# Tail of a fused decoder layer: three pieces of the first half's gate products made by GpSimd

## What was changed

Pieces 3, 4 and 5 of the first half (rows 6, 5 and 4; five `tensor_tensor` products) are made by GpSimd, in the order 5, 4, 3, under a semaphore of their own. They stand in GpSimd's queue behind the first `power(1, ...)` and ahead of the second. VectorE no longer makes them, and TensorE adds the first half's pieces in the order 0, 1, 2, 5, 4, 3.

```diff
-        tail_rows = [sem("tail_rows0"), sem("tail_rows1")]
+        tail_rows, pool_rows = [sem("tail_rows0"), sem("tail_rows1")], sem("pool_rows")
...
-        def gate_rows(p, piece):
+        def gate_rows(eng, p, piece):
...                                   # nc.vector.tensor_tensor -> eng.tensor_tensor throughout
             def tail(g):
                 products("tail", g, 3)
-                for k in (1, 2):
-                    for s in range(2):
-                        power(k, g - 1, s)
+                power(1, g - 1, 0)
+                pool.wait_ge(tail_ln2_read, 1)
+                pool.wait_ge(tail_conv_read, CH - LATE)
+                for piece in (5, 4, 3):
+                    gate_rows(nc.gpsimd, 0, piece).then_inc(pool_rows, 1)
+                power(1, g - 1, 1)
+                power(2, g - 1, 0)
+                power(2, g - 1, 1)
                 pool.wait_ge(ln_ready[2], 2 * g)
...
-                        gate_rows(p, piece).then_inc(tail_rows[p], 1)
+                        gate_rows(nc.vector, p, piece).then_inc(tail_rows[p], 1)
...
                 gates(0, (2,))
                 ln_normalise(1, g - 1, x2, 1)
-                gates(0, (3, 4, 5))
                 gates(1, (0, 1, 2, 3, 4, 5))
...
                     for piece in pieces:
-                        pe.wait_ge(tail_rows[p], piece + 1)
-                        last = sum_rows(p, ROWS[piece], o, piece == 0, piece == 5)
-                    if piece == 5:
+                        if p == 0 and piece > 2:
+                            pe.wait_ge(pool_rows, 6 - piece)
+                        else:
+                            pe.wait_ge(tail_rows[p], piece + 1)
+                        last = sum_rows(p, ROWS[piece], o, piece == 0, piece == pieces[-1] and len(pieces) > 3)
+                    if len(pieces) > 3:
                         last.then_inc(tail_sum, 1)
...
-                sums(0, (2, 3, 4, 5), bank_v)
+                sums(0, (2, 5, 4, 3), bank_v)
                 sums(1, (0, 1, 2, 3, 4, 5), bank_x)
```

More of the change, by code:

```diff
@@ L260, in gate_rows @@
                                  [list(q.ap[0]), [WRAP, 2 * KC * CH], [1, 2], [1, CI]])
-                return nc.vector.tensor_tensor(o[:, :, 2 * piece:2 * piece + 2],
+                return eng.tensor_tensor(o[:, :, 2 * piece:2 * piece + 2],
                                                pc[:, :, 16 * piece:16 * piece + 16].rearrange("p n (s j) -> p n s j", j=CI),
@@ L265, in gate_rows @@
                 r = piece - 1
-                nc.vector.tensor_tensor(o[:, :, CI - r, 0:r], pc[:, :, DIAG[CI - r]:DIAG[CI - r] + r],
+                eng.tensor_tensor(o[:, :, CI - r, 0:r], pc[:, :, DIAG[CI - r]:DIAG[CI - r] + r],
                                         q[:, :, CI - r:CI], ALU.mult)
-                return nc.vector.tensor_tensor(o[:, :, CI - r, r:CI], pc[:, :, DIAG[r]:DIAG[r] + CI - r],
+                return eng.tensor_tensor(o[:, :, CI - r, r:CI], pc[:, :, DIAG[r]:DIAG[r] + CI - r],
                                                q[:, :, 0:CI - r], ALU.mult)
@@ L271, in gate_rows @@
             twice = bass.AP(half.tensor, half.offset, [list(half.ap[0]), list(half.ap[1]), [0, 2], [1, 4]])
-            return nc.vector.tensor_tensor(o[:, :, 4].rearrange("p n (r j) -> p n r j", r=2), twice,
+            return eng.tensor_tensor(o[:, :, 4].rearrange("p n (r j) -> p n r j", r=2), twice,
                                            q[:, :, 4:12].rearrange("p n (r j) -> p n r j", r=2), ALU.mult)
```

## The computation

```python
x = x + attention(layernorm(x), w_qkv, w_o)                 # 16 heads of 128
x = x + mixing(ctx, ctx, layernorm(x), ssm_kernel, D)       # below
x = x + linear(layernorm(x), sign(w) * mean|w|, bias)

def mixing(k, v, q, kernel, D, head_dim=8):
    kv  = einsum('bhil,bhjl->bijhl', k, v)                  # 8x8 products of a head
    out = causal_convolution(kv, kernel) + kv * D           # along l, by FFT in the reference
    return einsum('bijhl,bhil->bjhl', out, q)               # gate by q, sum over i
```

## The kernel as it stood

| | before |
|---|---|
| median of 3 executions | 557.8 us |
| profiled execution | 557.7 us, span 555.9 us |
| TensorE matmul busy | 545.8 us (98%) |
| VectorE busy | 385.8 us (69%) |
| ScalarE busy | 326.4 us (59%) |
| GpSimd busy | 135.4 us (24%) |
| granted TensorE clock | 9 or more tenths in all 40 slices of the span |

### One profiled run, no edit

One profiled execution on the slowest core, in us unless ns is written; L12 is line 12 of the kernel. 1 busy time (PEld: TensorE's weight loads), 2 busy tenths in 40 slices (PEclk: granted clock), 3 DMA queues, 4 the chain that ended last, 5 costly groups with the idle time before them and its releaser, 6 DMA issues.

```text
span 555.9 us, 9826 instructions
## 1 busy us (share of the span) xinstructions
PE 545.8 (98%) x3463; PEld 489.8 (88%) x3463; DVE 385.8 (69%) x726; ACT 326.4 (59%) x955; POOL 135.4 (24%) x201
## 2 busy tenths in 40 slices
PE   8999999999999999999999999999999999999895
PEld 6888888889888888899988888899898889999895
DVE  5588666663768987645576898665466799663784
ACT  3777776665566656556566665646657665646500
POOL 4433395341000005323010003523000001632012
PEclk9999999999999999999999999999999999999999
DMA  7898473213212322124221232214122224142001
GB/s 249 285 348 331 148 222 116 77 39 114 62 54 76 114 77 77 39 86 143 76 75 47 69 115 77 75 40 152 40 75 77 77 58 138 37 146 81 2 1 38
DMA packets 46545, 57.70 MB, mean 104 GB/s; under 512 B 3456, under 2 KB 31520, under 8 KB 46368
## 3 DMA queue, kind: packets, MB, share of 16 engines
q1 hardware_dynamic: 46496, 57.07, 32.0%
HBM read 46.55 MB, written 12.61 MB: 106 GB/s over the span
## 4 chain that ended last, share of the span: by engine, by line
PE 93%; DVE 4%; issue 1%; ACT 1%; POOL 1%; DVEq 0%; POOLq 0%; ACTq 0%
PE bank_s L1071 10%; PE bank_q L1002 5%; PE bank_q L1000 5%; PE bank_v L1002 5%; PE bank_v L1000 5%; PE bank_q L1001 5%; PE bank_o L1000 5%; PE bank_v L1001 5%; PE bank_o L1002 5%; PE bank_o L1001 5%; PE bank_k L1000 5%; PE bank_k L1002 5%; PE bank_k L1001 5%; PE bank_x L1149 3%; PE bank_c L1080 3%; PE bank_c L1082 3%
## 5 line engine op out<-in xcount | busy, mean ns | idle before, releaser
L449 POOL TENSOR_TENSOR shared<-ctx_T 128x256 f32<-128x256 f32 (+7 forms) x128 | 67.4, 561 | 230.5 <-DVE ln L770 161.7
L543 ACT ACTIVATE probs<-bank_s,neg_max 128x128 f32<-128x128 f32 x256 | 90.7, 369 | 53.3 <-DVE neg_max L715 53.2
L739 DVE TENSOR_TENSOR v_sb<-bank_c,v_sb 128x512 f32<-128x512 f32 x64 | 44.2, 690 | 61.2 <-PE bank_c L1082 60.0
L731 DVE TENSOR_TENSOR probs_lo<-probs,probs_hi 128x512 fp32r<-128x512 f32 x64 | 51.1, 798 | 36.7 <-ACT probs_hi L551 36.6
L1000 PE MATMUL bank_o<-wo_hi,vals_hi 128*128 128x256 f32 x252 | 71.1, 282 | 0.5 <-DVE vals_lo L743 0.5
L1002 PE MATMUL bank_o<-wo_hi,vals_lo 128*128 128x256 f32 x252 | 70.6, 280 | 0.0
L1001 PE MATMUL bank_o<-wo_lo,vals_hi 128*128 128x256 f32 x252 | 70.6, 280 | 0.0
L1071 PEld LDWEIGHTS bank_s<-arena 128*128 128x128 f32 x512 | 65.3, 191 | 3.0
L1071 PE MATMUL bank_s<-arena 128*128 128x128 f32 x512 | 67.4, 274 | 0.0
L561 ACT ACTIVATE vals_hi<-v_sb 128x512 fp32r<-128x512 f32 x63 | 39.7, 630 | 47.1 <-DVE v_sb L739 47.1
L715 DVE TENSOR_REDUCE neg_max<-bank_s 128x4 f32<-128x512 f32 x64 | 44.1, 689 | 31.7 <-PE bank_s L1071 30.7
(11 more groups left out here) (178 smaller groups left out, 1272.1 us busy)
## 6 DMA issues: line engine op xcount, KB each, us to landing
w_hi<-split_weights SPq DMA_DIRECT2D x52, 256.0 KB, 2.6
w_lo<-split_weights SPq DMA_DIRECT2D x52, 256.0 KB, 2.9
w_raw<-in_L_attn_w_qkv SPq DMA_DIRECT2D x32, 128.0 KB, 3.4
split_weights<-w_hi SPq DMA_DIRECT2D x16, 256.0 KB, 3.0
split_weights<-w_lo SPq DMA_DIRECT2D x16, 256.0 KB, 3.8
arena<-in_x SPq DMA_DIRECT2D x8, 256.0 KB, 4.2
shared<-in_L_attn_w_qkv SPq DMA_DIRECT2D x8, 256.0 KB, 4.3
shared<-in_L_attn_w_o SPq DMA_DIRECT2D x8, 256.0 KB, 5.0
```

The costliest lines, as they stand in the source:

```text
L449: last = nc.gpsimd.tensor_tensor(o, k_i, k_j, ALU.mult)
L543: last = nc.scalar.activation(probs[:, b], bank_s[:, b * SEQ:(b + 1) * SEQ], ACT.Exp, bias=neg_max[:, h % 2, b:b + 1], accum_out=row_sum[: ...
L731: nc.vector.tensor_tensor(probs_lo[:, h % 2], probs[:, :, :], probs_hi[:, h % 2].bitcast(F32), ALU.subtract).then_inc(probs_lo_ready, 1)
L739: nc.vector.tensor_tensor(v, bank_c[:, :], v, ALU.mult).then_inc(vals_ready, 1)
```

## Measured

The edit hardly moved the run time (+0.38%).

The changed kernel took 559.61 us (median of 7 executions, 559.37 to 561.19) against 557.80 us (7 executions, 557.64 to 558.39). The ratio is 1.0038, with a 95% interval of 1.0026 to 1.0049: slower.

The account below looks back on a forecast made before the run. The prediction took TensorE to bound this part of the tail: 0 gained from VectorE's relief, and TensorE's second-half sum later by likeliest 1.5 us, taking 557.8 us to 559.3 us, range 558.0 to 560.6.

Parts of the forecast that it names:

- VectorE's relief is worth nothing: Tail: VectorE finishes its gates at 539.1 us, then waits for TensorE's sum; the 1.9 us of products removed gain 0.
- The path goes through the second `rstd`: Second half's normalisation: `rstd`, now behind five GpSimd products, ends near 532.6 to 533.9 us instead of 531.5.
- The five products take 4.3 us alone and 2 us more beside VectorE: GpSimd's queue ahead of `rstd`: products start at 525.9 us, up to 4.3 us long, held up 2 us, ending near 531.9.
- the forecast's rival: GpSimd and VectorE at full speed together: rows end at 530.1 us, time stays 557.8 us; chance of within 0.2%: 0.27.
- How the 2 us were made up: GpSimd beside VectorE's first-half pieces: 2.36 us of pieces 0 and 1 and 0.7 of piece 2 delay it 2 us.
- one pair of rows: Near 497.17 us: GpSimd's 192-element product took 956 ns beside a VectorE product, the 224-element one before it 560.
- The sum: Whole change: 0 gained, TensorE's second-half sum later by 0.7 to 2.4 us, likeliest 1.5, nothing behind absorbing it.

Follow-up runs that it names:

- a variant whose wait was equally long: The changed kernel with the second `rstd` ahead of GpSimd's last piece (3) instead of behind it: 561.25 us, ratio 1.0051.

## Review

### Why the prediction was right

The forecast was 559.3 us, slower, with a range of 558.0 to 560.6; the kernel took 559.61 us against 557.8. Point by point, with the times of the profiles:

- *VectorE's relief is worth nothing.* Right. The step was that VectorE is done with its gates before TensorE is, and later waits for TensorE's sum. With the three pieces cut to a sixteenth on VectorE and made nowhere else, the kernel took 557.83 us against 557.77, nothing beyond the scatter.
- *The path goes through the second `rstd`, which now stands behind GpSimd's products.* Right, and this is where the time went. TensorE's wait for the normalised second half grew from 0.67 to 1.96 us, and from that transpose to the start of the last operation it took 20.32 us before and after. GpSimd's products ran from 526.47 to 532.64 us and `rstd` started as they ended.
- *The five products take 4.3 us alone and 2 us more beside VectorE.* Right in size: 4.2 us with VectorE's first two pieces cut away, 6.17 us with them. That rules out the forecast's rival, both engines side by side at full speed. **The main cause of the loss is that the two engines' products hold each other up.** With VectorE's first two pieces cut to a sixteenth, and GpSimd's products and their place in the queue left as they were, the kernel took 557.77 us, the time of before, and TensorE's wait was 0.67 us. Cutting the same two pieces in the kernel before gave 557.79 us, so the cut is worth nothing in itself.
- *How the 2 us were made up.* Wrong, and it came out by luck. The forecast let GpSimd lose about two thirds of every VectorE product beside it (0.45 us of 0.7, from one pair of rows): 1.5 us to the first two pieces and 0.45 to the third. In the trace GpSimd's 512- and 192-element products lost 1.00 and 0.98 us to the first two pieces, 1.98 of these pieces' 2.36, and none to the third, where VectorE did the waiting (its 64-element product took 1.19 us in place of 0.27). The two thirds were a misreading: in that pair of rows GpSimd's product came up at 497.38 us, 0.2 us after VectorE's had begun at 497.17, so that only the rest of it was left to be waited for.
- *The sum.* The forecast's own times give less than its figure: `rstd` done near 532.6 in place of 531.5 us is 1.1 us, and the likeliest delay was put at 1.5 without a term for the rest. In the first profile of the changed kernel the delay of TensorE is 1.30 us; the other half microsecond of the measured 1.8 was there at the first projection already.
- *What the prediction left out: VectorE is held up as well.* It counted only GpSimd's waiting. In fact each engine waits out a whole instruction of the other. VectorE's second product took 2.20 us in place of about 1.2, and its moments came 0.9 us later after its first piece than before. The sum still came out because in the first profile GpSimd's last product ended later still (532.64 us, the moments at 531.7) and so covered it. In a second profile of the same kernel the turns fell another way and the delay was 1.78 us in place of 1.30.
- *What the prediction did not have at all: the clock.* It took the delay alone for the price of the wait. After a wait of 2.47 us, in that second profile, TensorE was granted 0.66 of full speed, on average, from 535 to 540 us, and 0.50, its lower level of 1.2 GHz, from 536 to 538. Thirty-two matmul records took 5.36 us there in place of 3.74. That is 1.6 us on top, and five executions of the unaltered kernel on another occasion gave 560.80 to 561.22 us (median 561.05, ratio 1.0055 to the 557.96 us of the kernel before on that occasion), above the forecast range. Two of the seven executions behind the measured time had a mean clock of 0.997 and 0.996, and took 560.55 and 561.19 us; the other five had 0.999. With a variant whose wait was equally long (2.48 us), filling 2.0 us of it with unused matmuls brought the time from 561.25 to 559.52 us, the clock to 1.00 and the sum to 3.74 us, with the other engines' rows as they were; without the filling, two executions of that variant had kept a mean clock of 0.999 or more and took 559.63 and 560.07 us. Of the changed kernel's twelve executions on the two occasions, five kept the clock and six lie above the forecast range. That the measured median lies inside it is in part luck: on the occasion that gave it, five of seven kept the clock, on the other none of five. For the rest the forecast's sum is short by this term.

The Trainium skill, *SBUF — State Buffer*, section "Who interferes with whom", has the rule of the first cause: VectorE and GpSimd share a pair of SBUF ports, held as an exclusive lock for a whole instruction, and a `tensor_tensor` with both inputs in SBUF contends for it with GpSimd's reads. The traces agree: GpSimd's 512-element product took 2.22 us beside a 1.2 us VectorE product and 1.22 us without it. The Trainium skill, *Perfetto Trace Analysis*, section "Optimizing Scalar/DVE Operations", warns that because of this shared port moving operations between the two engines might not help; here the time rose by 1.8 us.

The two normalising `tensor_scalar` operations were held up as well: 1.66 us in place of 0.73 while GpSimd ran two products (with `rstd` moved ahead of GpSimd's last piece). Each has one tensor input and two per-partition scalars, all in SBUF. The same section of the Trainium skill's page *SBUF — State Buffer* says that a VectorE operation with at most one SBUF input, outside the two-port modes, does not contend, and also that `tensor_scalar` can enter such a mode and can then contend. The trace gives no sign of a faster mode: unheld, the second of the pair adds 0.32 us to the first for 256 elements; VectorE's products of 192 and 320 elements followed each other at 0.27 and 0.40 us. Whether the scalars or a mode make it contend was not tried, so the rule is neither borne out nor refuted.

What stays open: the half microsecond by which some executions start their first projection late (9.9 or 10.4 us) is found in kernels with and without the change, and its cause was not looked for. Which of the two orders of turns an execution takes was read from single profiles only, so for the other executions it is not known how much of their time is the turns and how much a late start, nor after which wait their clock fell. No execution came near the 559.1 us that an early start with the shorter delay would give.

### What to carry to other kernels

Work moved from VectorE to GpSimd at a time when VectorE does two-input SBUF products was not done in parallel here: add both engines' lengths, and ask what small operation of either stands behind them (here a `rstd` of 0.7 us that TensorE waits for). Relief of an engine is worth nothing where the trace shows that engine waiting for TensorE soon after. When a change lengthens a wait of TensorE in a stage that it otherwise fills, look at the granted clock behind the wait, in several executions, and put its cost into the range.

### What was not expected of the hardware

- The turns between VectorE's and GpSimd's two-input products are taken both ways: a VectorE product of 1.2 us took 2.20 us behind a GpSimd one, and a GpSimd product of 1.22 us took 2.22 us behind a VectorE one. Which order they fall in changed the delay from 1.30 to 1.78 us in the same kernel.
- `tensor_scalar` on VectorE, with one tensor input, was held up by GpSimd's products: 1.66 us in place of 0.73 for two.
- Waits of 0.67 and 1.96 us, with TensorE busy before them, left the granted clock at 1.00 in the stretch behind; waits of 2.47 and 2.48 us were followed by 0.66, at a cost of 1.6 us, in the profiles here. Two executions of the kernel whose profile shows the wait of 1.96 us had a lower mean clock too (0.997 and 0.996); their waits were not recorded.
